# Row maxima turned into 32 long rows and moved in two transfers; the last down-projection groups reordered; one value product and two merges moved

### Which function is being tuned?

```python
def _lora_linear(x, w, a, b):
    base = jnp.einsum('bsd,od->bso', x, w)                      # w1, w3: 1376x512, w2: 512x1376
    low = jnp.einsum('bsr,or->bso', jnp.einsum('bsd,rd->bsr', x, a), b)   # rank 16
    return base + low * 2.0
xn = _layernorm(x)                                              # x: 4 x 256 x 512
q = (xn @ wq).reshape(B, T, 32, 16); k = xn @ wk; v = xn @ wv
scores = jnp.einsum('bqhd,bkd->bhqk', q, k) * 0.25              # causal mask
probs = softmax(where(causal, scores, -inf))
s = jnp.einsum('bhqk,bkd->bqhd', probs, v).reshape(B, T, C) @ wo
h1 = _lora_linear(xn, w1, A1, B1); h3 = _lora_linear(xn, w3, A3, B3)
g = silu(_lora_linear(silu(h1) * h3, w2, A2, B2))
out = x + s * g
```

### What was edited?

The 128x32 block with the negated, split maxima was turned by one instruction, which turns each 32x32 block in place, into four blocks of 32 rows; eight transfers of 16 rows of 32 took it to `stack`. Now four instructions, one for each 32 partitions, write their blocks side by side into a tile of 32 partitions by 128, and two transfers of 16 rows of 128 move it. The last eight groups of both halves of the down projection get another order; the gates of the first half are put on the sixth and the eighth of them. In slot 12 the value product stands at group 8, not 9. The "wa" product (3, 0) moves from slot 3, group 10 to slot 4, group 2, and (5, 0) from slot 10, group 1 to group 2.

```diff
--- before.py
+++ after.py
@@ -46,7 +46,7 @@
 
 ACT_TILES = (1, 3)
 Q_DMAS = 6
-M_DMAS = 8
+M_DMAS = 2
 
 TURN = 32
 U_DMAS = 6
@@ -55,15 +55,15 @@
 BRIDGE = 2
 PER_SLOT = 13
 
-PV_IN = {16: 3}
+PV_IN = {12: 8, 16: 3}
 LOW_ON_POOL = range(HT)
 
 MERGE_IN = {0: (9, 1), 1: (11, 1), 2: (12, 1), 3: (12, 6), 4: (13, 7), 5: (14, 7)}
 
 DIRECT = 2
 
-UP_MERGE_IN = {(1, 0): (0, 8), (1, 1): (0, 10), (2, 0): (2, 1), (2, 1): (2, 7), (3, 0): (3, 10), (3, 1): (6, 1),
-               (4, 0): (7, 7), (4, 1): (8, 8), (5, 0): (10, 1), (5, 1): (10, 12)}
+UP_MERGE_IN = {(1, 0): (0, 8), (1, 1): (0, 10), (2, 0): (2, 1), (2, 1): (2, 7), (3, 0): (4, 2), (3, 1): (6, 1),
+               (4, 0): (7, 7), (4, 1): (8, 8), (5, 0): (10, 2), (5, 1): (10, 12)}
 MAX_AT, MMOVE_AT, PV_AT, EXP_AT = (0, 3, 5), 9, 9, (9, 11, 12)
 
 
@@ -140,12 +140,13 @@
                     group.append(("gsplit", ahead // HT, ahead % HT))
                 if n == 1 and half == 0 and k + 4 < HT:
                     group.append(("w2", k + 4))
-                if half == 0 and k == HT - 1 and n >= 2:
-                    group += [("gate", 0, 2 * pair), ("gate", 0, 2 * pair + 1)]
                 groups.append(group)
 
         last = groups[-8:]
-        groups[-8:] = [last[n] for n in (0, 1, 2, 4, 3, 6, 5, 7)]
+        groups[-8:] = [last[n] for n in (0, 1, 2, 4, 7, 6, 3, 5)]
+        if half == 0:
+            groups[-3] += [("gate", 0, 0), ("gate", 0, 1)]
+            groups[-1] += [("gate", 0, 2), ("gate", 0, 3)]
         return groups
 
     def output(half):
@@ -311,7 +312,7 @@
         rowmax = sb("rowmax", [P, 2, 4, 2])
 
         msplit = sb("msplit", [P, TURN], F32R)
-        mturn = sb("mturn", [P, TURN])
+        mturn = sb("mturn", [TURN, P])
         p0 = sb("p0", [P, 2, 2, 2, SEQ])
         p1 = sb("p1", [P, 2, 4, P])
         turned = sb("turned", [P, 512])
@@ -522,11 +523,10 @@
         def by_batch(cols):
             return cols.rearrange("p (b t q) -> p b t q", t=2, b=2)
 
-        def m_rows(u, e, n):
+        def m_rows(u, e):
 
             r0 = e * UPPER + QK_ROWS
-            rows = stack[(u // 2) % 2][r0:r0 + 2].bitcast(F32).rearrange("r j (t b q) -> r (j t) b q", t=2, b=2)
-            return rows[:, :, u % 2, n * TURN:(n + 1) * TURN]
+            return stack[(u // 2) % 2][r0:r0 + 2].bitcast(F32).rearrange("r j (t b q) -> r (j t) b q", t=2, b=2)[:, :, u % 2, :]
 
         def q_source(k, e, part):
             return qsplit[e * UPPER:(e + 1) * UPPER, k % 2, part, :].bitcast(F32)
@@ -612,10 +612,8 @@
 
                 b2 = u % 2
                 sp.wait_ge(m_ready, u + 1)
-                for n in range(P // TURN):
-                    for e in range(2):
-                        r0 = n * TURN + e * TURN // 2
-                        sp.dma_start(m_rows(u, e, n), mturn[r0:r0 + TURN // 2, :]).then_inc(m_moved, 16)
+                for e in range(2):
+                    sp.dma_start(m_rows(u, e), mturn[e * TURN // 2:(e + 1) * TURN // 2, :]).then_inc(m_moved, 16)
 
             def load_B13(part):
                 t0, t1 = LORA_TILES[part]
@@ -1239,7 +1237,10 @@
                         dve.wait_ge(m_split, u + 1)
                         if u >= 1:
                             dve.wait_ge(m_moved, 16 * M_DMAS * u)
-                        nc.vector.transpose(mturn[:], msplit[:].bitcast(F32)).then_inc(m_ready, 1)
+                        for n in range(P // TURN):
+                            block_rows = slice(n * TURN, (n + 1) * TURN)
+                            last = nc.vector.transpose(mturn[:, block_rows], msplit[block_rows, :].bitcast(F32))
+                        last.then_inc(m_ready, 1)
                 elif kind == "turn":
                     u = step[1]
                     half, o, b2 = unit(u)
```

### What does the profiler show before the change?

The page is one execution under the profiler, slowest core; times in us unless marked ns, Lnnn a source line. Parts: engine busy times, 40 slices in busy tenths (PEclk is TensorE's granted clock), DMA queues, the critical chain, the costliest instruction groups (busy, mean ns, idle before and its releaser), DMA issues.

```text
span 312.3 us, 7023 instructions
## 1 busy us (share of the span) xinstructions
PE 304.8 (98%) x2553; PEld 236.2 (76%) x2553; DVE 225.1 (72%) x796; ACT 124.5 (40%) x190; POOL 137.3 (44%) x134
## 2 busy tenths in 40 slices
PE   7999999999999989999999999998999999999996
PEld 3976888778688777778778777867678768687885
DVE  7885987956796978399897849898676672553544
ACT  4766426024415431623515152545517355732000
POOL 1636294204306362563414133837779213793000
PEclk9999999999999999999999999999999999999999
DMA  7996473206301922082163118127321000220122
GB/s 233 325 275 117 129 118 105 67 3 101 66 3 32 150 62 65 22 170 71 37 103 70 25 52 132 39 69 114 92 71 51 22 4 0 69 67 2 67 103 101
DMA packets 17354, 26.57 MB, mean 85 GB/s; under 512 B 4484, under 2 KB 5092, under 8 KB 17320
## 3 DMA queue, kind: packets, MB, share of 16 engines
q1 hardware_dynamic: 17128, 25.92, 35.6%
q10 hardware_dynamic: 192, 0.20, 0.3%
HBM read 16.86 MB, written 2.10 MB: 61 GB/s over the span
## 4 chain that ended last, share of the span: by engine, by line
PE 84%; DVE 7%; SPq 3%; DMA 3%; issue 1%; ACT 1%; POOL 0%
PE bank L802 31%; PE bank L902 19%; PE bank_pair L673 4%; PE bank_pair L674 4%; PE bank_pair L675 4%; PE bank_pair L870 4%; PE bank_pair L831 2%; DVE bank_pair L1226 2%; PE bank_pair L857 2%; PE bank_pair L706 2%; PE bank_pair L874 2%; PE bank_pair L838 2%; DMA stack<-qsplit 2%; SPq L618 2%; PE bank_pair L854 2%
## 5 line engine op out<-in xcount | busy, mean ns | idle before, releaser
L802 PE MATMUL bank<-xsplit,w 64*128 64x512 f32 x1056 | 138.8, 392 | 0.0
L802 PEld LDWEIGHTS bank<-xsplit,w 64*128 64x128 f32 x1056 | 100.7, 185 | 14.6 <-issue 1.4
L1226 DVE CUSTOM_DVE_ANT_0 bank_pair<-bank_pair,mask 128x256 f32<-128x256 f32 (+1 forms) x256 | 82.8, 395 | 19.0 <-PE bank_pair L831 18.0
L1056 ACT ACTIVATE p<-bank_pair 128x1024 f32<-128x1024 f32 x48 | 48.5, 1028 | 55.8 <-PE bank_pair L854 49.9
L1381 POOL TENSOR_SCALAR_AFFINE_SELECT p<-p 128x512 f32<-128x512 f32 (+1 forms) x48 | 37.7, 789 | 67.0 <-ACT p L1056 66.8
L1317 POOL TENSOR_TENSOR w<-raw,w 128x512 fp32r<-128x512 f32 x22 | 28.3, 1295 | 45.4 <-DVE mturn L1242 27.4
L902 PE MATMUL bank<-w,xsplit 64*128 64x512 f32 x336 | 41.8, 390 | 0.3 <-PE bank L902 0.3
L902 PEld LDWEIGHTS bank<-w,xsplit 64*128 64x128 f32 x336 | 31.9, 185 | 7.1 <-issue 1.5
L1226 DVE DVE_READ_ACCUMULATOR2_ANT rowmax<- 128x1 f32 x256 | 36.9, 144 | 0.0
L1045 ACT ACTIVATE g<-bank 128x512 f32<-128x512 f32 x22 | 13.2, 599 | 42.2 <-PE bank L802 34.6
L902 PE MATMUL bank<-w,wq_s 64*128 64x512 f32 x192 | 24.7, 392 | 0.8 <-DVE g L1210 0.8
(11 more groups left out here) (125 smaller groups left out, 419.4 us busy)
## 6 DMA issues: line engine op xcount, KB each, us to landing
stack<-qsplit SPq DMA_DIRECT2D x48, 128.0 KB, 4.4
raw<-in_w13T SPq DMA_DIRECT2D x22, 256.0 KB, 4.6
raw<-in_w2T SPq DMA_DIRECT2D x11, 256.0 KB, 2.9
g<-in_x SPq DMA_DIRECT2D x8, 256.0 KB, 5.2
stack<-mturn SPq DMA_DIRECT2D x128, 2.0 KB
raw<-in_xT SPq DMA_DIRECT2D x8, 256.0 KB, 2.9
outT<-p SPq DMA_DIRECT2D x7, 256.0 KB, 2.0
raw<-in_wq SPq DMA_DIRECT2D x4, 256.0 KB, 5.1
```

The costliest lines, as they stand in the source:

```text
L802: mm = pe.matmul(bank[2 * half + w][:, :], w13[rows, t % 2, w, w_part, c * P:(c + 1) * P], x_parts(c, half)[m_part][rows], start=not strai ...
L1056: nc.scalar.activation(out, aux_both(step)[:, :, :], ACT.Exp, scale=SCORE_SCALE).then_inc(exp_done, 1)
L1226: last = nc.vector.tensor_tensor_reduce(out=scores, in0=scores, in1=m, scale=1.0, scalar=-3.0e38, op0=ALU.add, op1=ALU.max, accum_out=out)
```

### How long did it take before?

| what | before |
| --- | --- |
| time, median of 3 runs | 313.54 us (313.23 to 314.09) |
| the profiled execution, its own time | 314.0 us |
| its span | 312.3 us |
| TensorE (PE) busy | 304.8 us |
| VectorE (DVE) busy | 225.1 us |
| ScalarE (ACT) busy | 124.5 us |
| GpSimd (POOL) busy | 137.3 us |
| granted TensorE clock | 1.00 |
| transfers of maxima, `stack<-mturn` | 128 of 2.0 KB |
| turns of maxima, L1242 | 16 |

### What was predicted before the run?

The prediction took the kernel as bound by TensorE, so only its waits count. Its terms, -1.1 - 0.5 - 0.3 + 0.3 = -1.6, led from 313.54 to 311.9 us, range 310.9 to 313.3.

### Did it help?

Run time went up by 1.2%.

The changed kernel takes 317.81 us in the median of 6 runs (316.4 to 320.05), beside 314.35 us (313.23 to 315.0, 6 runs) for the kernel before. The ratio is 1.0124, with a 95% interval of 1.0074 to 1.0173: the change made the kernel slower, where a faster one was forecast. The medians are 3.5 us apart, the means (318.07 and 314.18 us) 3.9. The profiled execution took 316.4 us, the shortest of the six, with a span of 314.7 us: 2.4 us over the span before. The traces can explain those 2.4 us. What the longer executions lost beyond that isn't in a trace: two of them, of 319.55 and 320.05 us, had a granted clock of 0.992 and 0.995, but one took 318.68 us at 1.0.

The account below looks back on a forecast made before the run.

Parts of the forecast that it names:

- The extra of a turn: Three more VectorE transposes in each of 16 units, estimated at 0.3 us extra a unit, 0.63 us at most.
- This is hidden except before 212 us.: Extra transposes cost nothing except before 212 us, where VectorE works unbroken and TensorE waits 0.8 us for a gate: +0.3.
- The strongest way to a slower kernel: Four transposes cost 0.63 us every unit, score banks release late: ten 0.3 us waits, about 314.9 us; slower 0.07.
- The query moves: At 110 us scores wait 1.1 us for query moves queued behind eight maxima transfers; two transfers remove it: -1.1.
- The order of the last groups: Twice the second pair switches straight/crossed right behind its own group; another pair's group now goes in between: -0.3.
- The moved merges: The merge holding an exponent product 0.3 us and the merge product waiting 0.2 us for ScalarE are moved: -0.5.
- The moved value product: In slot 12, should not help, as its turn begins at 208.42 us, right when VectorE is free.

### Why was the prediction wrong?

**The main cause.** The kernel became slower because the maxima of each of 16 units (8 heads of one batch) are turned by four VectorE instructions instead of one. With the four turns alone put into the kernel before, and its eight transfers kept, it took 319.31 us beside 314.76, ratio 1.0150 (1.0112 to 1.0189); with the two new transfers but one small turn, 313.18 us, ratio 0.9989 (0.9954 to 1.0025). In the traces the turns cost 4.0 us with eight transfers and 4.1 us with two (2.87 lost with four turns, 1.27 gained with one), counted from unit 1 to unit 15, and 0.3 us more ahead of that.

**The extra of a turn: estimated at 0.3 us a unit, "0.63 us at most". Wrong, and this is one half of the miss.** The estimate let the four overlap. They don't: 0.84 us for four of 0.20 us, beside 0.21 us for one over all 128 partitions. Even the bound was too low, as the next instruction used to begin before the single turn had ended, and behind four it doesn't; counted from start to start, what follows the turn came 0.74 to 0.75 us later (48.84 to 48.98 us before, 50.79 to 51.67 with four turns; a single 32x32 turn let it begin after 0.14 us too).

**"This is hidden except before 212 us." Wrong, and this is the step that turned the sign.** The prediction looked for TensorE's waits in the profile before, found one for VectorE that the turns could lengthen, and took all other places as slack. A wait of zero doesn't say how much slack there is. At 50 us in the kernel before, the product that needs the gate (the last VectorE step of an up-projection group) started 0.14 us after the gate's end; with four turns it did the same, after a wait of 0.83 us. There was nothing to spare, and the product came 0.78 us later. The same came about at six more places that showed no wait before, so that the kernel before with four turns and two transfers, and nothing else changed, has waits for gates at 53 and 111 us, for merges at 141, 154, 212 and 226 us, and for a turn at 200 us, of 0.3 to 0.8 us each. The one place that the prediction did charge, at 212 us, got no worse: 0.58 us there instead of 0.80, probably as TensorE came to it later, by the waits before it.

**The strongest way to a slower kernel** had this mechanism in the main, four turns at their full 0.63 us that make VectorE late in several slots, with ten waits of 0.3 us, and gave 314.9 us. It was right in kind, but the waits were for gates, merges and a turn, not for score banks: seven of 0.3 to 0.8 us, 3.3 us in all, with losses beside them that show as busy time. With a chance of 7% for slower it was held too unlikely: a bound on the slack at each product that VectorE releases was to be had from the timeline and wasn't taken.

**The query moves, which stood in the queue behind eight transfers of maxima, -1.1 us: right.** With two transfers and no dearer turns TensorE's wait of 1.08 us at 111 us is gone and nothing comes in its place; the kernel is 1.27 us ahead at unit 15. In the changed kernel it is gone too, but a wait for a gate of 0.33 us stands shortly ahead of that place, one of those that the turns brought.

**The order of the last groups, -0.3 us: right in kind, too small.** The rest of the change alone, with the old maxima part, took 313.5 us, ratio 0.9973 (0.9951 to 0.9994), and its trace gains 0.85 us in the last stretch, from the last unit's scores to the first output product. The term was read from the idle time. A pair of banks that switches between straight and crossed right behind its own group also spends time that the profile counts as busy: around the first switch, 24 products took 3.27 us before and 2.83 us in the new order.

**The moved merges, -0.5 us: wrong.** The change starts two of the products that are merged into the weights at a later group. 0.3 us was to come from the merge that held an exponent product at 84 us. That wait went, but the moved product shifted the rotation of bank pairs, and a score product of unit 4 then waited 0.49 us for its maxima to be read: a loss of 0.15 to 0.2 us. The 0.2 us of the product that waits for ScalarE's exponent was put down to the wrong product: it is the one at 185 us (group 12 of slot 10), which the change leaves where it was, and it waits 0.23 to 0.24 us in all six traces.

**The moved value product, nothing: right.** From unit 11 to unit 13, with the rest of the change alone, the kernel gains or loses under 0.1 us.

**The sum.** Counted from unit 1 on, the change is +4.1 for the turns, -1.3 for the transfers, +0.2 for the merges and -0.85 for the order, about 2.2 us in all, and the trace of the changed kernel shows +2.2. With the 0.3 us that the turns cost ahead of unit 1 that makes 2.5, and the two traced spans are 2.4 us apart. The forecast had +0.3, -1.1, -0.5 and -0.3. The median of the times is worse by 3.5 us and the mean by 3.9; the part of it above the traced execution isn't explained, and no run was made for it.

### What carries over to other kernels?

Ahead of lengthening any work on an engine that feeds the bottleneck, read the slack at each hand-over (end of the feeding instruction against the start of the one that needs it, less what a hand-over takes where there is a wait, here 0.14 us), not just the waits: a place with nothing to spare can show no wait, and all that is added there is lost. An engine at 72% with idle time of its own can still be in series in every slot. Fewer transfers are worth only the wait behind their issues, here once in 16 units, and are a bad trade for instructions that recur in every unit; and where banks are dealt out in turn, moving one product ahead moves who shares a bank with whom.

### What did the runs show of the hardware?

- A turn of 32x32 takes VectorE 0.200 us, one of 128x32 0.211 us, and four of 32x32 from four different partitions start 0.21 us apart, with the next instruction 0.03 to 0.04 us behind the last one's end. Behind one turn alone, of 128x32 or of 32x32, the next instruction began 0.13 to 0.14 us after its start and overlapped with it, and the maxima instructions ahead overlap too (0.47 us long, one each 0.38 us). So whether neighbours overlap has to be read for each sequence; what ends it here stays open.
- From the end of a VectorE instruction to the start of the TensorE product that waited for it 0.14 us passed (53.08 to 53.22 us).
- Issuing a transfer takes the SyncE queue 0.61 us whether it moves 2 KB in rows of 128 bytes or 8 KB in rows of 512.
- A bank switch that waits for the group just before it costs TensorE 0.43 us, half of the 0.85 us that the new order gained over two of them, while its row of waits shows 0.15: the rest is hidden in the busy time. Switches with another pair's group in between cost nothing that shows.
